# Float32 conditional layer plus gated LoRA layer: the output tiles of the conditional layer computed in pairs, and some operand splits moved

**Profiler page.** How to read it: one execution, slowest core, us unless ns; L and a number is a source line. 1 busy time by engine, 2 the same in 40 slices (tenths; PEclk the granted TensorE clock), 3 DMA queues, 4 the chain that set the end, 5 groups by cost and what they waited for, 6 DMA issues and landing times.

```text
span 395.7 us, 5686 instructions
## 1 busy us (share of the span) xinstructions
PE 390.4 (99%) x2186; PEld 332.5 (84%) x2186; DVE 301.7 (76%) x429; ACT 184.0 (46%) x281; POOL 39.9 (10%) x67
## 2 busy tenths in 40 slices
PE   7999999999999999999999999999999999999996
PEld 7888888888888888888888888888888888888885
DVE  4897966779699999974457786768868999998311
ACT  5877734748632444222146676256746224441000
POOL 0101100110000040021172000000000002201110
PEclk9999999999999999999999999999999999999999
DMA  7998872768430056485669877356083102642222
GB/s 260 397 352 287 309 279 84 262 214 297 157 106 0 28 181 181 169 282 197 217 215 368 339 244 241 108 174 234 17 274 113 40 0 83 189 156 81 80 80 80
DMA packets 21083, 72.96 MB, mean 184 GB/s; under 512 B 2816, under 2 KB 2832, under 8 KB 21056
## 3 DMA queue, kind: packets, MB, share of 16 engines
q1 hardware_dynamic: 15840, 55.58, 40.4%
q0 software_dynamic: 4928, 15.97, 11.4%
q10 hardware_dynamic: 288, 1.05, 0.7%
HBM read 64.20 MB, written 8.39 MB: 183 GB/s over the span
## 4 chain that ended last, share of the span: by engine, by line
PE 97%; DMA 1%; ACT 0%; DVE 0%; ACTq 0%; issue 0%
PE bank_x L783 30%; PE bank_x L787 15%; PE bank_y L768 9%; PE bank_y L770 9%; PE bank_y L769 9%; PE bank_x L770 8%; PE bank_x L769 8%; PE bank_x L768 8%; PE bank_y L827 2%; DMA raw<-x 1%; PE bank_y L847 0%; ACT x_hl L483 0%; DVE out_sb L577 0%; ACTq L340 0%; ACT wc_hl L483 0%
## 5 line engine op out<-in xcount | busy, mean ns | idle before, releaser
L783 PE MATMUL bank_x<-x_hl,wc_hl 128*128 128x512 f32 x512 | 128.9, 393 | 0.8 <-ACT wc_hl L483 0.8
L526 DVE TENSOR_TENSOR wc_hl<-raw,wc_hl 128x1024 fp32r<-128x1024 f32 x90 | 108.4, 1220 | 19.4 <-ACT wc_hl L465 19.4
L465 ACT CAST wc_hl<-raw 128x1024 fp32r<-128x1024 f32 x90 | 93.6, 1051 | 59.8 <-DVE raw L530 23.6
L783 PEld LDWEIGHTS bank_x<-x_hl,wc_hl 128*128 128x128 f32 x512 | 92.1, 189 | 18.0 <-ACT wc_hl L483 1.5
L787 PEld LDWEIGHTS bank_x<-x_hl,wc_hl 128*128 128x128 f32 x512 | 70.0, 190 | 5.1
L787 PE MATMUL bank_x<-x_hl,wc_hl 128*128 128x256 f32 x512 | 71.5, 282 | 0.0
L417 POOL DMA_DIRECT2D out<-out_sb x28 | 15.3, 545 | 250.5 <-DVE out_sb L577 229.2
L494 ACT COPY xc_low<-bank_x 128x256 f32<-128x256 f32 x64 | 23.6, 369 | 32.7 <-PE bank_x L787 32.7
L669 DVE TENSOR_TENSOR xp<-bank_x,xc_low 128x256 f32<-128x256 f32 x64 | 26.9, 420 | 15.5 <-ACT xc_low L494 14.7
L569 DVE SCALAR_TENSOR_TENSOR out_sb<-bank_x,bias_sb,out_sb 128x512 f32<-128x512 f32 x32 | 23.5, 746 | 18.1 <-PE bank_x L770 15.1
L770 PE MATMUL bank_x<-x_hl,wc_hl 128*128 128x512 f32 x96 | 37.4, 389 | 0.0
(11 more groups left out here) (86 smaller groups left out, 478.5 us busy)
## 6 DMA issues: line engine op xcount, KB each, us to landing
raw<-w_cond SPq DMA_DIRECT2D x62, 512.0 KB, 4.8
raw<-w_base SPq DMA_DIRECT2D x24, 512.0 KB, 5.7
out_sb<-x POOLq DMA_DIRECT2D x32, 256.0 KB, 5.5
raw<-x SPq DMA_DIRECT2D x14, 512.0 KB, 5.1
out<-out_sb POOLq DMA_DIRECT2D x28, 256.0 KB, 2.3
raw<-x ACTq DMA_DIRECT2D x2, 512.0 KB, 3.7
raw<-w_cond SPq DMA_DIRECT2D x4, 256.0 KB, 3.8
out<-out_sb SPq DMA_DIRECT2D x4, 256.0 KB, 2.0
```

The costliest lines, as they stand in the source:

```text
L465: nc.scalar.copy(split_dst(key, HI), split_src(key)).then_inc(hi_done, 1)
L526: nc.vector.tensor_tensor(split_dst(key, LO), split_src(key), split_dst(key, HI).bitcast(F32), ALU.subtract).then_inc(lo_done, 1)
L783: nc.tensor.matmul(ps[:], wc_hl[:, slot_of(s, t), HI, k], x_hl[:, s % 2, k].rearrange("p h n -> p (h n)"), start=(k == 0), stop=False)
```

**Starting point.**

- time, median of 3: 397.78 us (397.38 to 397.85)
- time of the profiled execution, and its span: 397.48 us, span 395.7 us
- TensorE busy (matmuls): 390.4 us, 99%
- VectorE busy: 301.7 us, 76%
- ScalarE busy: 184.0 us, 46%
- share of the chain that ended last: TensorE: 97%
- TensorE's waits for other engines' work, all of them: 1.2 us (for the memset behind the warm-up) and 0.8 us (for the first cast of weights)
- one high part of 128x1024 (ScalarE): 1051 ns
- one low part of 128x1024 (VectorE): 1220 ns
- sum, and low part, of an output tile (VectorE): 420 ns each

**Computes.**

```python
# x: (8, 256, 1024) float32; ids: 8 adapters; weight: (8, 1024, 1024)
w = weight[ids]
xc = einsum('bsi,boi->bso', x, w)             # conditional layer: one 1024x1024 matrix per sequence
xf = xc.reshape(-1, 1024)
probs = softmax(xf @ W_router.T)              # 8 experts
topk_p, topk_i = top_k(probs, 2)              # normalised, scattered to combine (n, 8)
h = einsum('nd,erd->ner', xf, A_stack) * combine[..., None]      # rank 16
lora = einsum('ner,eor->no', h, B_stack) * 2.0
out = x + (xf @ W_base.T + b_base + lora).reshape(8, 256, 1024)
```

**Change tried.** The output tiles of a sequence are taken in groups: (0,1), (2,3), (4,5), (6,7) in the even sequences, and (0,1), (2,3), (4,5), (6), (7) in the odd ones. TensorE does the wide matmuls of both tiles and then the narrow ones of both. ScalarE and VectorE do the copy and the sum of both, then the high and the low part of both. The splits that belong to a pair's first tile stand behind its copy and its sum; those of its second tile stand behind the pair's low parts. In the last steps of each odd sequence, splits are held until behind tile 7: in the sequences 1 and 5 those of the steps 5, 6 and 7 (before: 6 and 7), which are three weight tiles of the next sequence.

`RESIDENT` puts the load and the split of the LoRA up weights, `b`, at tile 7 of sequence 0 (before: tile 5 of sequence 2). The sum and the split `bd` made from them stand at tile 1 of sequence 1 (before: tile 6 of sequence 2). The split of the LoRA down weights, `a`, stays at tile 5 of sequence 0.

```diff
@@ -64,7 +64,10 @@
 START_STEPS = [(0, 0, 8), (1, 0, 4), (1, 4, 8)]
 WARM, WARM_N = 26, 2 * P
 
-RESIDENT = {(0, 5): [("a", 0, 0)], (2, 5): [("b", 0, 0)]}
+
+COND_TILES = [[(0, 1), (2, 3), (4, 5), (6, 7)], [(0, 1), (2, 3), (4, 5), (6,), (7,)]]
+
+RESIDENT = {(0, 5): [("a", 0, 0)], (0, 7): [("b", 0, 0)]}
 
 
 def step_ring(s, t):
@@ -85,18 +88,25 @@
 def step_splits(s, t):
 
     items = step_ring(s, t)
-    if (s, t) == (2, 6):
+    if (s, t) == (1, 1):
         items = items + [("bd", 0, 0)]
     if s % GSEQS == GSEQS - 1 and t >= 4:
         items = items + [("T" if t < 6 else "S", s // GSEQS, (P1, t % 2))]
     return items
 
 
-def late_splits(s, t):
-
-    if t < KT - 2 or s % 2 and t < KT - 1:
-        return []
-    return step_splits(s, KT - 2) + step_splits(s, KT - 1) if s % 2 else step_splits(s, t)
+def early_splits(s, tiles):
+
+    return step_splits(s, tiles[0]) if tiles[0] < KT - 2 else []
+
+
+def late_splits(s, tiles):
+
+    held = {0: KT, 1: KT - 3, 2: KT, 3: KT - 2}[s % GSEQS]
+    steps = [t for t in tiles if t < held and (t != tiles[0] or t >= KT - 2)]
+    if tiles[-1] == KT - 1:
+        steps += range(held, KT)
+    return [key for t in steps for key in step_splits(s, t)]
 
 
 def slot_of(s, t):
@@ -488,19 +498,20 @@
             for g in range(GROUPS):
                 stages = base_splits(g)
                 for s in range(GSEQS * g, GSEQS * (g + 1)):
-                    for t in range(KT):
-                        c = s * KT + t + 1
-                        act.wait_ge(cond_done, c)
-                        nc.scalar.copy(xc_low[:, t % 2], bank_x[t % HT][:, TOK:]).then_inc(low_copied, 1)
-                        if t < KT - 2:
-                            for key in step_splits(s, t):
-                                hi(key)
-                        act.wait_ge(xc_summed, c)
-                        nc.scalar.copy(xc_hl[:, t, HI, s % 2 * TOK:(s % 2 + 1) * TOK],
-                                       xp[:, s // 2 % 2, t, s % 2 * TOK:(s % 2 + 1) * TOK]).then_inc(xc_hi, 1)
-                        for key in late_splits(s, t):
+                    for tiles in COND_TILES[s % 2]:
+                        for t in tiles:
+                            act.wait_ge(cond_done, s * KT + t + 1)
+                            nc.scalar.copy(xc_low[:, t % 2], bank_x[t % HT][:, TOK:]).then_inc(low_copied, 1)
+                            if t == tiles[0]:
+                                for key in early_splits(s, tiles):
+                                    hi(key)
+                        for t in tiles:
+                            act.wait_ge(xc_summed, s * KT + t + 1)
+                            nc.scalar.copy(xc_hl[:, t, HI, s % 2 * TOK:(s % 2 + 1) * TOK],
+                                           xp[:, s // 2 % 2, t, s % 2 * TOK:(s % 2 + 1) * TOK]).then_inc(xc_hi, 1)
+                        for key in late_splits(s, tiles):
                             hi(key)
-                        if s % GSEQS == 2 and t == 2:
+                        if s % GSEQS == 2 and tiles[0] == 2:
                             h_high(2 * g)
                     if s % GSEQS == 1:
                         exp_and_h(2 * g)
@@ -662,22 +673,23 @@
             for g in range(GROUPS):
                 stages = base_splits(g)
                 for s in range(GSEQS * g, GSEQS * (g + 1)):
-                    for t in range(KT):
-                        c = s * KT + t + 1
-                        xc = xp[:, s // 2 % 2, t, s % 2 * TOK:(s % 2 + 1) * TOK]
-                        dve.wait_ge(low_copied, c)
-                        nc.vector.tensor_tensor(xc, bank_x[t % HT][:, 0:TOK], xc_low[:, t % 2], ALU.add) \
-                            .then_inc(xc_summed, 1)
-                        if t < KT - 2:
-                            split(step_splits(s, t))
-                        dve.wait_ge(xc_hi, c)
-                        nc.vector.tensor_tensor(xc_hl[:, t, LO, s % 2 * TOK:(s % 2 + 1) * TOK], xc,
-                                                xc_hl[:, t, HI, s % 2 * TOK:(s % 2 + 1) * TOK].bitcast(F32),
-                                                ALU.subtract).then_inc(xc_lo, 1)
-                        split(late_splits(s, t))
-                        if s % GSEQS == 2 and t == 2:
+                    for tiles in COND_TILES[s % 2]:
+                        for t in tiles:
+                            dve.wait_ge(low_copied, s * KT + t + 1)
+                            nc.vector.tensor_tensor(xp[:, s // 2 % 2, t, s % 2 * TOK:(s % 2 + 1) * TOK],
+                                                    bank_x[t % HT][:, 0:TOK], xc_low[:, t % 2], ALU.add) \
+                                .then_inc(xc_summed, 1)
+                            if t == tiles[0]:
+                                split(early_splits(s, tiles))
+                        for t in tiles:
+                            dve.wait_ge(xc_hi, s * KT + t + 1)
+                            xc_of = xc_hl[:, t, :, s % 2 * TOK:(s % 2 + 1) * TOK]
+                            nc.vector.tensor_tensor(xc_of[:, LO], xp[:, s // 2 % 2, t, s % 2 * TOK:(s % 2 + 1) * TOK],
+                                                    xc_of[:, HI].bitcast(F32), ALU.subtract).then_inc(xc_lo, 1)
+                        split(late_splits(s, tiles))
+                        if s % GSEQS == 2 and tiles[0] == 2:
                             gate_h(2 * g)
-                        if s % GSEQS == 2 and t == 3:
+                        if s % GSEQS == 2 and tiles[0] == 4:
                             h_low(2 * g)
                     if s % GSEQS == 1:
                         make_gate(2 * g)
@@ -801,18 +813,21 @@
                     if b == KT:
                         mm.then_inc(cond_done, 1)
 
-            def cond(s, t):
-                pe.wait_ge(hi_done, SPLIT["w", s, t])
-                if t == 0:
-                    pe.wait_ge(lo_done, SPLIT["x", s, 0])
-                    pe.wait_ge(lo_done, SPLIT["x", s, 1])
-                ps = cond_bank(s, t)
-                for k in range(KT):
-                    wide(ps, s, t, k)
-                pe.wait_ge(lo_done, SPLIT["w", s, t])
-                for k in range(KT):
-                    mm = narrow(ps, s, t, k)
-                mm.then_inc(cond_done, 1)
+            def cond(s, tiles):
+
+                for t in tiles:
+                    pe.wait_ge(hi_done, SPLIT["w", s, t])
+                    if t == 0:
+                        pe.wait_ge(lo_done, SPLIT["x", s, 0])
+                        pe.wait_ge(lo_done, SPLIT["x", s, 1])
+                    ps = cond_bank(s, t)
+                    for k in range(KT):
+                        wide(ps, s, t, k)
+                for t in tiles:
+                    pe.wait_ge(lo_done, SPLIT["w", s, t])
+                    for k in range(KT):
+                        mm = narrow(bank_x[t % HT], s, t, k)
+                    mm.then_inc(cond_done, 1)
 
             def router(p):
 
@@ -898,13 +913,12 @@
 
             for g in range(GROUPS):
                 for s in range(GSEQS * g, GSEQS * (g + 1)):
-                    for t in range(KT):
-                        if s == 0 and t < 2:
-                            if t == 0:
-                                first_cond()
-                            continue
-                        cond(s, t)
-                        if s % GSEQS == 2 and t == 1:
+                    for tiles in COND_TILES[s % 2]:
+                        if s == 0 and tiles[0] == 0:
+                            first_cond()
+                        else:
+                            cond(s, tiles)
+                        if s % GSEQS == 2 and tiles[0] == 0:
                             gate_to_rows(2 * g)
                     if s % 2:
                         router(s // 2)
```

**Forecast.** The prediction took TensorE to bound the kernel where the change acts, hardly ever waiting. From 397.8 us it took 0.2 for starts and added 0.4 for a router stall: 398.0 us, range 397.1 to 399.7.

**Effect.** The edit cost 0.96% of the run time.

| | before | after |
|---|---|---|
| time, median of 6 runs | 397.65 us (397.18 to 398.25) | 401.59 us (400.49 to 402.19) |
| ratio | | 1.0096, interval 1.0085 to 1.0106 |
| profiled execution, its span | 397.48 us, 395.7 us | 400.93 us, 399.1 us |
| TensorE busy | 390.4 us | 392.1 us |
| VectorE busy | 301.7 us | 303.3 us |

The page after, part 4: the chain that ended last by engine, where TensorE had 97% before.

A forecast was written before the change was run, and what follows sets the result against it.

The forecast's parts named there:

- alternating between wide and narrow blocks costs nothing: On TensorE, wide and narrow blocks follow each other without a hole, so halving the changes of form returns nothing.
- 0.2 us gained at the starts of router and LoRA down: On TensorE, the odd tenth of a microsecond still to win where router and LoRA down begin: 0.2 us gained.
- The opposite case: On TensorE, each change of block form costs 0.05 us, so saved changes return 2.8 us, for 395.0 us; faster 0.1.
- The net work added to VectorE ahead of the router is 1.4 us, out of 4.9 us free: In sequences 0 and 1, splits of b and bd add work, one held weight split removes 1.2 us.
- these waits: On VectorE, pairs make it wait for ScalarE's cast ahead of each late split; no separate size given.
- A backlog of 1 to 2 us, seen once as a stall of 0 to 1 us; I add 0.4 us: At the first router, VectorE's late sums exceed 0.8 us to spare; once, since the second group moves no b.
- the last sum: At the router's last eighth, needed at about 53.7 us; before, it started at 52.54, leaving 0.8 us to spare.
- Nothing on the clock: At the router, the forecast had no term for a slower clock; the stall was added as 0.4 us.
- The gates slip by up to 1.2 us, hidden: After the router, the third held weight tile delays gates ready at 61.85 us; transposes come at about 65.

**Why the prediction was wrong.**

The main cause of the measured loss is that the splits of b, the LoRA up weights, and of bd, the sum made from them, were moved ahead of the first router, while the new order in a pair used up VectorE's slack there. The sum of tile 5, with which the router begins, came late, so that the router started 2.4 us later, and it ran 1.5 us longer, mostly at half the clock. With all work on b left out the changed kernel took 397.15 us instead of 401.59, level with the kernel before. Two mechanisms carry the loss. b holds one of six raw slots (the buffers in which loads land) until bd is split, which holds up the loads in order behind it: with b landing elsewhere the time was 399.11 us. And the splits of a pair's second tile, which stand behind the pair's low parts, make VectorE wait for ScalarE: with them behind their own tile's sum as well it was 396.89.

- **TensorE bounds the kernel and alternating between wide and narrow blocks costs nothing; 0.2 us gained at the starts of router and LoRA down.** The size was near, the place was another: a pair takes 5.57 us against 5.59 for two single tiles, some 0.5 us in all, so the alternation does cost a little, and no run shows a gain at those starts. With the stalls gone (b in a buffer of its own, and each tile's splits behind its own sum) the kernel took 0.9986 of the time before, interval 0.9977 to 0.9995. The opposite case, 2.8 us from fewer alternations, didn't come.
- **The net work added to VectorE ahead of the router is 1.4 us, out of 4.9 us free.** The work was counted rightly, but the free time wasn't free. From 12.0 to 50.2 us VectorE was busy 34.50 us before and 32.97 after: it did less in the same time although it had more to do. Its waits for ScalarE there came to 5.2 us instead of 4.0, those for weight casts to 4.5 us, 8 times, instead of 2.6 us, 4 times. The prediction named these waits and gave them no time of their own. That is one step that failed. By themselves they cost nothing here: with no work on b they came to 5.7 us, 9 times, and the kernel was as fast as before. They cost time where they and b's work together exceed the slack.
- **A backlog of 1 to 2 us, seen once as a stall of 0 to 1 us; I add 0.4 us.** This is the term that was mis-sized: the stall was 2.24 us, and with the longer router the term measured 3.9 us. The place was right, the first router, and so was "once": TensorE has no such wait in the second group. The prediction looked at the last sum, which the router needs for its last eighth; the one that stopped it was that of tile 5, needed at its start. What was missing is the raw slot. The x load behind b went out at 43.62 us instead of 35.01, the first weight tile of sequence 2 at 47.19 instead of 39.78, and ScalarE stood 2.2 us at its cast. The prediction counted the engines' work for b and not how long b's bytes occupy a slot in a ring that is served in order. Part of the delay is SyncE's read of the adapter number between these two loads: with this read made ahead the weight load followed 0.9 us behind the x load instead of 3.6, and the kernel took 399.70 us. With b in a buffer of its own 2.5 us of the loss went.
- **Nothing on the clock.** The prediction added a stall as idle time alone. Near the end of the gap of 2.24 us the granted clock fell to 0.50 of full, the level of 1.2 GHz, and stayed there for 3.4 us, and the router took 3.49 us instead of 1.95. Its last 8 matmuls started at 57.36, 0.6 us after their sum was ready at 56.72, so no wait for a sum is in this length. At full clock they would have waited for that sum and ended near 57.2 instead of 57.89 (an estimate from these rows), so that about 0.7 us are the net cost of the clock, and about 0.8 would have come from the late sum anyway. In the run with b in its own slot, gaps of 0.95 and 0.64 us left the clock at 1.00. The Trainium skill, page "TensorE: Matmul & The Clock Gate", section "HAM oscillation — how this bites in real kernels", says that waits between bursts of matmuls throttle the array to half rate, so that the work behind a gap is slow as well; this trace agrees, with 3.49 us against 1.95.
- **The gates slip by up to 1.2 us, hidden.** They slipped by 4.9 us (66.32 against 61.42), 3.9 of it with the router itself. The transposes of the gates came 3.9 us later too (69.10 against 65.25), and TensorE shows no wait for the gates. Right.

Moving b was no relief as such. With output tiles one at a time, as before, and only b and bd moved early, the kernel lost 1.4 us (399.12). With pairs and b in its old place the loss was 2.3 us (400.03), now in sequence 2, as gaps of 0.77 and 1.35 us ahead of weights whose casts came late. With the second tile's splits behind the pair's low parts, b's work fits in neither place.

Left open: the early order of the splits wasn't run with b still in the shared slot, nor with b in its old place. The division of the router's extra 1.5 us between clock and late sum is an estimate.

**What to carry to other kernels.**

When a load is moved in a ring of buffers, write down how long its bytes stay, up to the last reader, and which loads queue behind it; this can cost more than the work on it. When two engines hand work to each other, an order in which one step needs the other's answer for several items costs a wait each time, and the waits use up slack that busy shares show as free: put independent work (here the split of a weight tile) between the question and the answer. Look at the sum with which a stage begins as well as at the one with which it ends. A stall on TensorE should be priced with what runs behind it, at the lower clock if the gap is long (here 2.24 us was).

**What the runs showed of the hardware.**

- In a gap of 2.24 us at TensorE the granted clock fell from 1.00 to 0.50, and it stayed there for 3.4 us (54.2 to 57.6). Gaps of 0.95 and 0.64 us ahead of and in one router left it at 1.00, and so did gaps of 0.77 and 1.35 us in sequence 2, with b in its old place.
- Blocks of 8 wide and 8 narrow matmuls in turn take 5.59 us for two tiles, and 16 wide and then 16 narrow 5.57 us: a change of form costs about 0.01 us (an estimate: two changes saved for 0.02 us).
- Reading one number from memory into a register of SyncE takes two loads, one behind the other, and holds up the loads issued behind it. From the x load at 43.62 to the weight load at 47.19 there are 3.6 us; with the number read ahead 0.9 us (43.97 to 44.90). The first of the two took 0.84 us at the kernel's start and 1.76 us at 44.0, with the DMA engines 65% busy. The rows of the two, in the kernel after, give shortest, median and longest in ns:

```profile
L366 SPq TENSOR_LOAD <-ids_ptr x8: 823/1225/2059, 0.7 to 263.0; - x8
L366 SPq TENSOR_LOAD <-ids x8: 455/469/1551, 1.6 to 263.9; - x8
```

  The Trainium skill, page "DMA: Bandwidth & Descriptors", section "Latency and other measured facts", gives about 600 ns as the floor of such a load; here the second one has a median of 469 ns, so the measurement is below that floor, and the first is at twice it.
